# Graph network, last layer: messages split into three bf16 parts and summed by bf16 matmuls one block later

### What does this kernel compute?

```
messages   = silu(concat[nodes[src], edge_features] @ mw1 + mb1)
aggregated = segment_sum(messages, dst, num_segments=6250)
updated    = silu(concat[nodes, aggregated] @ uw1 + ub1) @ uw2 + ub2
return nodes + updated
```

### Which lines change?

The message in fp32 is cut into three parts that a bf16 matmul can take. The first is the upper half of each fp32 word of `msg`, read in place with a stride of two bf16 elements. The second is the upper half of `rest = msg - msg_high`, and the third is `last = rest - rest_high`, written as bf16. Two VectorE subtractions per block form `rest` (in the memory of `pre`) and `last`. The block's sum becomes nine bf16 matmuls (three tiles by three parts) that read the upper halves of the 0/1 matrix, and TensorE does it one loop step later; `add` moves from two steps later to three. A block's `pre` slot is now freed when its sum is done.

```diff
+NLAST = 2
+SUM_LAG = 1
-ADD_LAG = 2
+ADD_LAG = 3
...
+        rest = pre.rearrange("p q (t d) -> p q t d", t=BT)
+        msg_high = region[:, 2 * EF + 2 * PRE:2 * EF + 4 * PRE].rearrange("p (q t d h) -> p q t d h", q=NPRE, t=BT, h=2)
+        rest_high = region[:, 2 * EF:2 * EF + 2 * PRE].rearrange("p (q t d h) -> p q t d h", q=NPRE, t=BT, h=2)
+        last = region[:, 2 * EF + 4 * PRE:2 * EF + 4 * PRE + NLAST * BT * D].rearrange("p (q t d) -> p q t d", q=NLAST, t=BT)
...
                     if l == 3:
-                        mm = nc.tensor.matmul(summed_in(l, n)[:, 0:W], msg[:, n % NPRE, j, :], onehot[:, n % HOTS, j, :], start=(j == 0), stop=(j == BT - 1))
+                        for a, part in enumerate([msg_high[:, n % NPRE, j, :, 1], rest_high[:, n % NPRE, j, :, 1], last[:, n % NLAST, j, :]]):
+                            mm = nc.tensor.matmul(summed_in(l, n)[:, 0:W], part, onehot_h[:, n % HOTS, j, :, 1],
+                                                  start=(j == 0 and a == 0), stop=(j == BT - 1 and a == 2))
...
-                    for n in range(NB):
+                    for n in range(NB + ROWS_AT):
...
-                        pe.wait_ge(msg_ready, n + 1)
-                        sum_block(3, n)
+                        if SUM_LAG <= n < NB + SUM_LAG:
+                            pe.wait_ge(message_split, 2 * (n - SUM_LAG + 1))
+                            sum_block(3, n - SUM_LAG)
...
+                def message_rest(n):
+
+                    dve.wait_ge(msg_ready, n + 1)
+                    nc.vector.tensor_tensor(rest[:, n % NPRE], msg[:, n % NPRE], msg_high[:, n % NPRE, :, :, 1], ALU.subtract).then_inc(message_split, 1)
+
+                def message_last(n):
+
+                    dve.wait_ge(message_split, 2 * n + 1)
+                    after(dve, block_summed, BLOCKS_BEFORE[3] + n - NLAST + 1 if n >= NLAST else 0)
+                    nc.vector.tensor_tensor(last[:, n % NLAST], rest[:, n % NPRE], rest_high[:, n % NPRE, :, :, 1], ALU.subtract).then_inc(message_split, 1)
...
-                    after(dve, msg_ready, POOLED[m - NPRE] + 1 if m >= NPRE else 0)
-                    nc.vector.tensor_tensor(pre[:, m % NPRE], edge_bank(n)[:, 0:BT * D],
+                    after(dve, block_summed, BLOCKS_BEFORE[3] + n - NPRE + 1 if n >= NPRE else 0)
+                    nc.vector.tensor_tensor(pre[:, n % NPRE], edge_bank(n)[:, 0:BT * D],
...
+                        if 1 <= n < NB + 1:
+                            message_rest(n - 1)
                         if n < NB and n not in OWN:
                             add_features(n)
                         if ADD_LAG <= n < NB + ADD_LAG:
                             add(n - ADD_LAG)
+                        if 1 <= n < NB + 1:
+                            message_last(n - 1)
```

More of the change, by code:

```diff
@@ L394, in gnn_kernel @@
         msg_ready = sem("msg_ready")
+        message_split = sem("message_split")
         own_src_in = sem("own_src_in")
@@ L414, in gnn_kernel @@
                 ["z_mm", "z_ready", "row_mm", "rows_ready", "z_added"]]
-        USED[1] = USED[1] + ["sums_done", "degree_ready", "inverse_ready", "small_ready"]
+        USED[1] = [n for n in USED[1] if n != "res_ready"] + ["sums_done", "degree_ready", "inverse_ready", "small_ready"]
         st = [{n: sem(f"n{k}_{n}") for n in names} for k, names in enumerate(USED)]
@@ L907, in _ @@
                         else:
-                            nc.scalar.activation(msg[:, n % NPRE], pre[:, m % NPRE].rearrange("p (t d) -> p t d", t=BT),
+                            nc.scalar.activation(msg[:, n % NPRE], pre[:, n % NPRE].rearrange("p (t d) -> p t d", t=BT),
                                                  ACT.Silu).then_inc(msg_ready, 1)
```

### What does the profiler show before the change?

The page is one execution under the profiler, slowest core; times in us unless marked ns, Lnnn a source line. Parts: engine busy times, 40 slices in busy tenths (PEclk is TensorE's granted clock), DMA queues, the critical chain, the costliest instruction groups (busy, mean ns, idle before and its releaser), DMA issues.

```text
span 2493.7 us, 45976 instructions
## 1 busy us (share of the span) xinstructions
PE 2215.9 (89%) x14658; PEld 1337.6 (54%) x14658; DVE 1178.8 (47%) x3903; ACT 690.6 (28%) x1244; POOL 1651.8 (66%) x1687
## 2 busy tenths in 40 slices
PE   1479999999799999889999977899999999999988
PEld 0124444444344444444555445677777777777766
DVE  8867777777521111152233244444444444444443
ACT  5566666666340000040011024111111111111111
POOL 5776666666057777267666607777777777777775
PEclk9999999999899999999999987798999898999998
DMA  4368888888478988658878935344434443444442
GB/s 128 117 235 269 286 271 281 271 279 275 142 251 269 271 269 270 198 175 267 263 235 245 266 107 156 110 117 115 117 113 118 112 123 110 118 117 118 109 122 55
DMA packets 332203, 465.70 MB, mean 187 GB/s; under 512 B 35716, under 2 KB 281639, under 8 KB 325303
## 3 DMA queue, kind: packets, MB, share of 16 engines
q1 hardware_dynamic: 260776, 268.84, 36.7%
q0 software_dynamic: 63984, 131.14, 18.1%
q10 hardware_dynamic: 7200, 62.72, 6.5%
HBM read 378.93 MB, written 83.64 MB: 185 GB/s over the span
## 4 chain that ended last, share of the span: by engine, by line
PE 39%; POOL 26%; issue 13%; ACT 12%; DVE 6%; ACTq 3%; DVEq 1%; DMA 0%; POOLq 0%
PE bank L1005 28%; POOL gath L746 25%; ACT shared L814 11%; PE bank L1052 2%; ACTq L814 2%; PE bank L981 2%; PE bank L965 2%; PE bank L962 1%; PE bank L1029 1%; PE bank L1202 1%; PE bank L1203 1%; PE bank L1067 1%; ACTq L817 0%; PE bank L1068 0%; PE bank L1094 0%
## 5 line engine op out<-in xcount | busy, mean ns | idle before, releaser
L746 POOL DMA_INDIRECT gath<-table,src_sb x1593 | 1554.6, 976 | 655.3 <-issue 543.1
L1005 PE MATMUL bank<-region,parts 128*128 128x500 f16 x4116 | 970.2, 375 | 9.5 <-DVE dense_sum L1438 8.6
L1005 PEld LDWEIGHTS bank<-region,parts 128*128 128x128 bf16 x4116 | 362.4, 97 | 396.0 <-issue 16.6
L814 ACT CAST shared<-bank 128x490 f32 x600 | 373.2, 622 | 201.8 <-ACT shared L814 155.4
L1052 PE MATMUL bank<-shared,parts 128*128 128x384 bf16 x1890 | 352.5, 337 | 0.0
L1430 DVE TENSOR_TENSOR acc<-acc,bank 128x31 f32 (+1 forms) x548 | 105.8, 193 | 510.4 <-PE bank L965 373.2
L908 ACT ACTIVATE region<-region 128x384 f32<-128x384 f32 x260 | 135.8, 522 | 745.3 <-DVE region L1547 741.2
L1547 DVE TENSOR_TENSOR region<-bank,gath 128x384 f32<-128x384 f32 x260 | 144.5, 556 | 410.8 <-issue 237.4
L962 PE MATMUL bank<-onehot,region 128*128 128x31 f32 x1662 | 237.2, 281 | 79.6 <-DVE onehot L1420 40.1
L962 PEld LDWEIGHTS bank<-onehot,region 128*128 128x128 f32 x1662 | 239.2, 208 | 119.6 <-ACT region L908 104.5
L981 PE MATMUL bank<-region 128*128 128x490 bf16 x600 | 236.5, 402 | 50.9 <-ACT shared L814 36.4
(11 more groups left out here) (166 smaller groups left out, 1393.2 us busy)
## 6 DMA issues: line engine op xcount, KB each, us to landing
region<-counts SPq DMA_DIRECT2D x252, 625.0 KB
counts<-shared ACTq DMA_DIRECT2D x50, 1225.0 KB
region<-in_edge_T SPq DMA_DIRECT2D x138, 384.0 KB, 3.3
gath<-table,src_sb POOLq DMA_INDIRECT x1593
region<-counts SPq DMA_DIRECT2D x28, 500.0 KB
table<-parts SPq DMA_DIRECT2D x36, 384.0 KB, 2.6
shared<-in_src_row SPq DMA_DIRECT2D x17, 192.0 KB, 3.6
acc<-in_x SPq DMA_DIRECT2D x12, 256.0 KB, 5.4
```

What stands on the lines that cost most here:

```text
L746: pool.indirect_dma_start(out=(gath if l == 3 else gath_parts)[:, BT * place + j, :], out_offset=None, in_=table[l], in_offset=bass.Indire ...
L814: nc.scalar.copy(stage[:, g % 2, :, bass.ds(at, CW)], count_bank(t)).then_inc(counts_ready, 1)
L1005: mm = nc.tensor.matmul(sum_bank(ordinal).rearrange("p (b n) -> p b n", b=RG), parts[:, hi, a, :], ring[:, q, :, h * G:(h + 1) * G], start ...
```

### What were the times without the change?

| | before |
|---|---|
| time, median of 3 runs | 2497.14 us (2496.83 to 2498.54) |
| the profiled execution's own time | 2495.5 us |
| span of its trace | 2493.7 us |
| TensorE matmuls busy, share of the span | 89% |
| GpSimd (POOL) busy | 66% |
| VectorE (DVE) busy | 47% |
| ScalarE (ACT) busy | 28% |
| from 2000 to 2100 us: PE, DVE, ACT, POOL busy | 93.89, 45.71, 15.89, 75.73 us |
| same stretch, granted TensorE clock | 0.91 of full speed |

### Faster or slower?

New time over old: 1.0183, so slower.

| | before | after |
|---|---|---|
| time, median of 8 runs each | 2497.31 us (2495.26 to 2500.26) | 2543.9 us (2540.05 to 2546.18) |
| ratio, 95% interval | 1 | 1.0183 [1.0172, 1.0195] |
| span of the trace | 2493.7 us | 2542.0 us |
| 2000 to 2100 us: PE, DVE, ACT, POOL busy | 93.89, 45.71, 15.89, 75.73 us | 80.86, 70.28, 15.42, 77.14 us |

A forecast was written before the change was run, and what follows sets the result against it. The prediction took GpSimd's gathers to bound the last layer, so that only the tail after the last gather counted fully: 2497.1 + 1.3 = 2498.4 us, predicted as 2498.5 us with a range of 2494 to 2510 us.

The forecast's parts named there:

- GpSimd's gathers bound the last layer: Last layer, 1700 to 2440 us: 589 gathers take 561.3 us and gaps before them 179.5 us, together 740.8 of 740 us.
- TensorE's saving: Last layer's block sums: nine bf16 records replace six fp32 ones, saving at most about 1.6 us; TensorE waits for others anyway.
- A gather costs 1.26 us with its gap: GpSimd, last layer: 1.26 us per gather, 3.77 us per block of three; number and the one gatherless block in 15 unchanged.
- VectorE rises to about 76 of 100 us: VectorE, last layer: two subtractions add at most 1.1 us per block, busy time rises from 45.71, fitting below GpSimd's pace.
- The tail after the last gather: After the last gather: up to four subtractions of 0.55 us join the chain, shorter bf16 sums give part back; plus 1 to 1.5 us.
- The strongest way to a slower kernel: In-order VectorE stretches blocks from 3.77 to 3.9 us: 34 us over 260 blocks, about 2531 us; slower by over 0.2%: chance 0.24.
- The range of 2494 to 2510 us: Whole kernel: range around the predicted 2498.5 us, with chance 0.66 of a time within 0.2%.

### Why was the prediction wrong?

The main cause: each of the two subtractions of the split reads both its operands from SBUF, and an indirect gather that GpSimd starts in the meantime does not get on until VectorE's instruction is nearly over: one that began with some 407 ns of the first subtraction left took 283 ns longer. GpSimd has no slack in the last layer, so every such delay counts. From 1505 us to the last gather the same 772 gathers took 738.9 us before and 787.2 us after, with 235.3 and 235.4 us between them; 48.3 us is the whole difference of the spans, 2493.7 and 2542.0 us. With two such subtractions per block added to the old kernel, their results unused, it took 2541.2 us against 2496.46 us without them; in a pair of such kernels alike but for one operand, it took 2539.84 us with that operand in SBUF and 2495.37 us with it in PSUM.

- *GpSimd's gathers bound the last layer, and TensorE's saving is worth nothing there.* Right. The sums of a block fell from 0.82 to 0.39 us of TensorE's time, and with the subtractions cut to one column per tile the rest of the change left the time at 1.0001 [0.9991, 1.0011] of the kernel before.
- *A gather costs 1.26 us with its gap, and the change alters neither their number nor the block that gathers nothing.* This is the step that failed. The number stayed, but the price was taken as fixed: gather and gap were 738.9 + 235.3 us for 772, or 1.26 us, and became 787.2 + 235.4, or 1.32 us. What an instruction of VectorE does to an instruction of GpSimd beside it was in no term of the sum. The trace of the kernel before held the warning in its single records: 450 of the last layer's 780 gathers began with VectorE idle and took 944 ns on average, 270 began beside one of its instructions other than the addition and took 982. The addition, the one frequent instruction as long as the new ones, gave no sign: 60 gathers that began beside it took 944 ns, and it reads one operand from PSUM. A rarer instruction of the same length, in the row below this list, did give one.
- *VectorE rises to about 76 of 100 us and that fits.* Right in kind: 70.28 us were measured, and the old kernel with two added subtractions that read one operand from PSUM had 72.16 us of it and lost nothing.
- *The tail after the last gather grows by 1 to 1.5 us, since the subtractions of the last blocks stand in its chain.* It grew by 0.3 us, from 14.8 to 15.1 us: the nine bf16 matmuls of a block take 0.42 to 0.44 us there, and the two blocks' fp32 records had taken 2.75 us, which would pay for the subtractions; no run separates the two.
- *The strongest way to a slower kernel is that VectorE's order and load stretch a block to 3.9 us, 2531 us in all.* The side was right, and the size came near by chance (2543.9 us), but not the way: no queue formed. GpSimd waited 2.4 us for VectorE's semaphores against 3.4 us before, and its gaps stayed at 0.3 us.
- *The range of 2494 to 2510 us* left out any price that VectorE's new instructions could have on GpSimd's own, and so missed by 34 us.

The kernel before already held an instruction of VectorE with both operands in SBUF and as long as the new ones (L1519, a step of building the one-hots; from 1700 to 2440 us):

```profile
L1519 DVE TENSOR_TENSOR shared<-low,shared 128x384 f16<-128x384 f16 x14 | 7.8, 559 | 0.5
```

By the single records, 12 of the 780 gathers began beside it and took 1054 ns on average. It is too rare to cost much; the change added two such instructions to every block.

### What carries over to other kernels?

Where GpSimd's indirect gathers set the pace, an instruction of VectorE can be priced twice: by its own time, and by what it does to the gathers that start under it (here 48.3 us). Before such a change, sort the gathers of the old trace by what VectorE was running when they began; a class that is longer than the shortest ones shows which forms are dear. An operand that can stay in PSUM kept the same work free here (2495.37 against 2539.84 us); whether the split itself can be written so was not tried.

### What did the runs show of the hardware?

A gather was held up by the rest of VectorE's instruction. Sorted by what was left of one of the two subtractions of the changed kernel when a gather began (780 gathers of the last layer, against 943 ns, the shortest of them; worked out from the single records; classes of over 30 gathers):

| instruction | left of it, class | gathers | mean left | mean delay |
|---|---|---|---|---|
| first (fp32 out) | 150 to 250 ns | 43 | 234 ns | 111 ns |
| first | 350 to 450 ns | 72 | 407 ns | 283 ns |
| second (bf16 out) | 150 to 250 ns | 33 | 205 ns | 81 ns |
| second | 250 to 350 ns | 41 | 301 ns | 177 ns |
| second | 350 to 450 ns | 33 | 392 ns | 268 ns |

In each class the delay is what was left less some 124 ns. It is a wait for the end of the instruction and no sharing of speed, and the first 124 ns of a gather are not touched by it. Below 150 ns left, 57 gathers lost 4 ns (first) and 22 ns (second) on average; 12 of these, with only 22 ns left of the second, lost 62 ns, which fits the next instruction: it builds the 0/1 matrix from two SBUF tensors (L1425), was already running and had some 188 ns left.

Above 450 ns left it matters how soon after the subtraction's start the gather began. Eleven gathers, begun 45 to 95 ns after the subtraction's start with 485 ns of it left on average, lost 361 ns, again 124 ns less. Eighteen that began within its first 44 ns lost nothing (946 ns on average); there the subtraction was the longer one, 592 to 633 ns instead of the usual 547 (first) or 560 (second), and ended 589 to 592 ns after the gather's start. A subtraction that began over 100 ns after the start of a running gather was not held up: 298 of them lasted 543 to 560 ns.

In all, 316 gathers began beside one of the two subtractions and took 1102 ns on average, 50.1 us over 943 ns each; 97 began beside the addition with an operand in PSUM and neither subtraction, and took 946 ns; in the old kernel with two added subtractions that read one operand from PSUM, 241 began beside these and took 949 ns.

The Trainium skill, page "SBUF — State Buffer", section "SBUF: two separate sides", says that VectorE and GpSimd share one pair of SBUF ports as an exclusive lock, held for a whole instruction, and that a VectorE instruction with two SBUF inputs takes it against a GpSimd instruction that reads SBUF. On VectorE's side the traces agree: the gather reads its indices from SBUF (`src_sb` in its rows), the delay follows the end of the instruction (283 ns of delay with 407 ns left), and with one input in PSUM it is gone. On GpSimd's side they do not: a gather of 943 ns does not hold the ports for its whole length, since the 298 subtractions begun over 100 ns into one were not lengthened. Which of the gather's accesses it is that waits, the read of the indices or the writing of what it sends off, no run here shows.

Not expected was also that instructions with one SBUF input are not free either. With both instructions made multiplications of a single SBUF tensor, 385 ns long, 232 gathers that began beside them took 996 ns, 12.2 us over 943 ns each, and the kernel took 2508.26 us, 11.8 us more than the one before. The kernel before shows it too: 55 gathers that began with 150 to 250 ns left of one of its one-hot builds (L1526, one SBUF tensor, 279 ns) had 189 ns left on average and lost 61 ns. The Trainium skill, page "VectorE: DVE Perf Modes", section "Mode 2×_2P — use both read ports for one tensor", says that an instruction with a single source, in SBUF, can be run in a mode that reads this one tensor through both read ports, two results per cycle. That the new ones were shorter than the subtractions (385 against 550 ns) would fit, but no run here tells the mode of an instruction, so this part stays open.
